# Order of HBM loads against quadrant swaps in a two-sample graph attention kernel

## The diff under test

Three things change. In SyncE's order the loads of the third and fourth part of wo go behind the fill of chunk 5's stack, the four residual loads of sample 0 behind `exchange(4)`, the stores of sample 0 further behind, and `exchange(6)` ahead of the stores of tiles 2 and 3. The plans of h, v and the output of sample 0 start later, by two or three, one to four, and three to six slots; the q and k tiles move by zero to six slots and are cut otherwise. The last two parts of wo are rounded at slots 77 and 78.

```diff
-QK_PLAN = {(0, 1): ((-3, (5, 5, 2), 0, 1), (-1, (2, 5, 5), 2, 3)),
-           (0, 2): ((2, (4, 4, 4), 5, 13), (4, (1, 4, 5, 2), 8, 14)),
-           (0, 3): ((9, (9, 3), 15, 26), (10, (1, 3, 2, 3, 3), 17, 27)),
-           (1, 0): ((31, (2, 3, 2, 3, 2), 36, 42), (35, (2, 0, 0, 2, 0, 0, 4, 4), 43, 44)),
-           (1, 1): ((51, (2, 2, 0, 2, 0, 0, 3, 3), 59, 60), (58, (1, 2, 3, 3, 3), 63, 63)),
-           (1, 2): ((63, (1, 3, 3, 2, 3), 68, 74), (67, (2, 0, 0, 2, 0, 0, 4, 4), 75, 76)),
-           (1, 3): ((83, (1, 0, 0, 2, 0, 0, 5, 4), 91, 92), (91, (3, 2, 3, 2, 2), 96, 96))}
-V_PLAN = {(1, 0): (22, (4, 0, 0, 5, 3), 27), (1, 1): (26, (1, 3, 2, 3, 2, 1), 32),
-          (1, 2): (42, (1, 2, 3, 3, 2, 1), 48), (1, 3): (47, (2, 3, 3, 3, 1), 52)}
-O_PLAN = {(0, 0): (75, (3, 2, 3, 3, 1), 80), (0, 1): (79, (1, 3, 2, 3, 3), 84),
-          (0, 2): (95, (1, 2, 3, 3, 3), 100), (0, 3): (99, (1, 0, 0, 2, 0, 0, 4, 5), 107)}
+QK_PLAN = {(0, 1): ((-3, (6, 4, 2), 0, 1), (-1, (3, 4, 5), 2, 3)),
+           (0, 2): ((2, (5, 4, 3), 5, 13), (4, (2, 4, 5, 1), 8, 14)),
+           (0, 3): ((9, (9, 3), 16, 26), (10, (1, 3, 3, 3, 2), 18, 27)),
+           (1, 0): ((32, (1, 3, 3, 4, 0, 0, 1), 39, 42), (38, (1, 0, 1, 4, 5, 1), 44, 45)),
+           (1, 1): ((51, (1, 0, 0, 2, 0, 0, 5, 4), 59, 60), (59, (3, 3, 3, 2, 1), 64, 64)),
+           (1, 2): ((63, (2, 3, 2, 3, 2), 68, 75), (67, (3, 0, 0, 2, 0, 0, 5, 2), 75, 79)),
+           (1, 3): ((89, (2, 5, 2, 3), 93, 94), (92, (0, 3, 3, 3, 2, 1), 98, 98))}
+V_PLAN = {(1, 0): (26, (8, 4), 28), (1, 1): (28, (2, 3, 3, 2, 2), 33),
+          (1, 2): (43, (1, 3, 3, 3, 2), 48), (1, 3): (48, (3, 3, 2, 4), 52)}
+O_PLAN = {(0, 0): (80, (5, 4, 3), 84), (0, 1): (83, (5, 0, 0, 2, 0, 0, 4, 1), 91),
+          (0, 2): (98, (4, 5, 0, 0, 2, 0, 0, 1), 106), (0, 3): (105, (4, 4, 3, 1), 109)}
-HT_PLAN = ((17, 18, 19), (18, 19, 20), (19, 20, 21), (21, 22, 23))
+HT_PLAN = ((19, 20, 21), (20, 21, 22), (22, 23, 24), (23, 24, 25))
-ROUND_WO_AT = (53, 54, 61, 62)
+ROUND_WO_AT = (53, 54, 77, 78)
@@ SyncE @@
             fill_stack(1, 0)
-            load_wo(2)
-            load_wo(3)
             load_adj(1, 0)
             load_adj(1, 1)
             exchange(3)
             load_adj(1, 2)
             load_adj(1, 3)
             fill_stack(1, 1)
+            load_wo(2)
+            load_wo(3)
+            exchange(4)
             for nt in range(NT):
                 load_residual(0, nt)
-            exchange(4)
+            fill_stack(1, 2)
             store(0, 0)
+            exchange(5)
             store(0, 1)
-            fill_stack(1, 2)
-            exchange(5)
             fill_stack(1, 3)
+            load_residual(1, 0)
+            exchange(6)
             store(0, 2)
-            load_residual(1, 0)
+            store(0, 3)
             load_residual(1, 1)
-            store(0, 3)
-            exchange(6)
             load_residual(1, 2)
             load_residual(1, 3)
```

## What the kernel has to compute

```python
h = jnp.maximum(_layernorm(x, axis=-1), 0.0)
q, k, v = split_heads(h @ Wq.T), split_heads(h @ Wk.T), split_heads(h @ Wv.T)
bias = (adj + adj)[:, None]
a = jnp.einsum('bhnd,bhmd->bhnm', q, k) * D ** (-0.5) + bias
p = softmax(where(row_nonzero, a, -inf), axis=-1)       # nan -> 0
o = jnp.einsum('bhnm,bhmd->bhnd', p, v)                 # heads merged again
out = x + o @ Wo.T
```

## Where the time went without the edit

| what | value |
|---|---|
| median of 2 runs | 249.82 us (243.56 and 256.08) |
| the profiled execution's own time | 246.13 us |
| its span on the slowest core | 244.3 us |
| spans of the 8 cores | 235.2 to 244.3 us |
| TensorE busy | 212.2 us (87%) |
| VectorE busy | 169.9 us (70%) |
| ScalarE busy | 154.5 us (63%) |
| DMA, share of 16 engines | 69.1%, 39.86 MB |
| chain that ended last: TensorE / SyncE's queue / VectorE / DMA | 46% / 18% / 15% / 9% |
| granted TensorE clock in the slices of 6.1 us | 0.9 or more in all but four: 0.5 from 67 us, 0.5 from 134 us, 0.8 from 141 us, 0.7 from 208 us |
| TensorE busy, slices from 128 and 134 us | 50% and 20% |
| VectorE busy, slices from 37 to 67 us, and from 67 us | 80 to 90%, and 30% |

### One profiled run, no edit

The page is one execution under the profiler, slowest core; times in us unless marked ns, Lnnn a source line. Parts: engine busy times, 40 slices in busy tenths (PEclk is TensorE's granted clock), DMA queues, the critical chain, the costliest instruction groups (busy, mean ns, idle before and its releaser), DMA issues.

```text
span 244.3 us, 4600 instructions; the slowest of 8 cores (235.2 to 244.3 us)
## 1 busy us (share of the span) xinstructions
PE 212.2 (87%) x1478; PEld 158.3 (65%) x1478; DVE 169.9 (70%) x438; ACT 154.5 (63%) x361; POOL 65.1 (27%) x73
## 2 busy tenths in 40 slices
PE   7999999966589999999895299969998878698995
PEld 7888888744357865885674157745785556376774
DVE  3860059998937789769864298769867987249463
ACT  2456177578726986988797058746885697358520
POOL 3437341171005211605273008010531201003010
PEclk9999999999959999999999589999999999799999
DMA  6975997798602976878999968957987979300013
GB/s 150 350 233 139 234 244 160 164 212 203 154 3 64 213 177 152 190 160 205 216 161 206 170 162 223 214 121 187 212 197 174 221 210 213 101 0 4 0 46 129
DMA packets 19127, 40.15 MB, mean 164 GB/s; under 512 B 4000, under 2 KB 4256, under 8 KB 18976
## 3 DMA queue, kind: packets, MB, share of 16 engines
q1 hardware_dynamic: 19104, 39.86, 69.1%
HBM read 10.49 MB, written 2.10 MB: 52 GB/s over the span
## 4 chain that ended last, share of the span: by engine, by line
PE 46%; SPq 18%; DVE 15%; DMA 9%; issue 8%; ACT 2%; POOLq 0%; POOL 0%; DVEq 0%; ACTq 0%
SPq L401 14%; PE proj_ps L488 14%; PE o_ps L637 11%; DMA swapped<-turned 9%; PE s_ps L592 6%; DVE ring L733 6%; PE t_ps L600 5%; DVE turned L746 5%; SPq L414 3%; PE o_ps L646 3%; PE s_ps L567 2%; PE s_ps L488 1%; PE t_ps L610 1%; DVE stats L688 1%; PE s_ps L506 1%
## 5 line engine op out<-in xcount | busy, mean ns | idle before, releaser
L896 ACT ACTIVATE ring<-ring,neg_max 128x512 f32<-128x512 f32 x128 | 92.0, 719 | 39.2 <-DVE neg_max L733 38.9
L733 DVE CUSTOM_DVE_ANT_0 ring<-s_ps,adj_sb 128x512 f32<-128x512 f32 x128 | 83.9, 677 | 18.8 <-PE s_ps L592 16.9
L592 PE MATMUL s_ps<-qk_stack 96*128 96x512 f32 x128 | 58.0, 466 | 3.6 <-DVE neg_max L733 3.2
L600 PE MATMUL t_ps<-ident,ring 128*128 128x128 f32 x288 | 43.4, 274 | 4.0 <-ACT pT L902 3.5
L746 DVE STREAM_TRANSPOSE turned<-ring 128x512 f32<-128x512 f32 x56 | 38.0, 698 | 10.9 <-DMA swapped<-turned 10.9
L600 PEld LDWEIGHTS t_ps<-ident,ring 128*128 128x128 f32 x288 | 34.8, 141 | 14.9 <-ACT ring L896 6.3
L592 PEld LDWEIGHTS s_ps<-qk_stack 96*128 96x128 f32 x128 | 23.7, 190 | 15.8 <-DVE neg_max L733 9.6
L751 DVE COPY pT<-t_ps 128x512 f32<-128x512 f32 x25 | 17.2, 690 | 17.8 <-PE t_ps L600 17.8
L902 ACT ACTIVATE pT<-t_ps 128x512 f32<-128x512 f32 x39 | 22.6, 580 | 2.8 <-PE t_ps L600 2.8
L896 ACT ACTIVATION_READ_ACCUMULATOR ring<-ring,neg_max 128x1 f32 x128 | 24.1, 188 | 0.0
L996 POOL TENSOR_TENSOR r_row<-r_small 128x512 f32<-128x512 f32 (+2 forms) x10 | 8.8, 884 | 53.2 <-DVE r_small L768 53.2
(11 more groups left out here) (113 smaller groups left out, 367.8 us busy)
## 6 DMA issues: line engine op xcount, KB each, us to landing
swapped<-turned SPq DMA_DIRECT2D x112, 128.0 KB, 2.4
qk_stack<-qk_parts SPq DMA_DIRECT2D x96, 128.0 KB, 2.4
rows<-in_x SPq DMA_DIRECT2D x8, 256.0 KB, 6.6
adj_sb<-in_adj SPq DMA_DIRECT2D x8, 256.0 KB, 9.4
v_first<-in_x SPq DMA_DIRECT2D x8, 256.0 KB, 3.9
out<-v_first SPq DMA_DIRECT2D x7, 256.0 KB, 2.1
turned<-in_wv SPq DMA_DIRECT2D x1, 1024.0 KB, 8.9
wo_stage<-in_wo SPq DMA_DIRECT2D x4, 256.0 KB, 7.8
```

The costliest lines, as they stand in the source:

```text
L592: nc.tensor.matmul(s_ps[:, g % (AHEAD + 1), :], stack[:, 0, j, nt * P:(nt + 1) * P], stack[:, 1, j, :], start=True, stop=True).then_inc(sc ...
L600: mm = nc.tensor.transpose(t_bank("p", g)[:, m * P:(m + 1) * P], ring[:, g % RING, m * P:(m + 1) * P], ident[:, :])
L733: nc.vector.tensor_tensor_reduce(ring[:, g % RING, :], s_ps[:, g % (AHEAD + 1), :], adj_sb[:, nt, :], -2.0, 3e38, ALU.add, ALU.min, neg_ma ...
L896: nc.scalar.activation(ring[:, g % RING, :], ring[:, g % RING, :], ACT.Exp, bias=neg_max[:, g % UNITS:g % UNITS + 1], scale=-1.0, accum_ou ...
```

## Measured

Faster: a run takes 4.1% less time than it did.

The changed kernel takes 236.58 us (median of 11 runs) against 246.75 us (median of 10 runs) for the kernel before. The ratio is 0.959, with a 95% interval of 0.953 to 0.964: 10.2 us less. The ratios leave out executions in which the cores of one die ran longer at a lower granted clock, and the medians may hold some of them. The profiled execution's span on the slowest core is 234.9 us against 244.3 us.

What follows compares the result with a forecast made beforehand. Bound by a dependence ring: swaps must land before TensorE weighs and VectorE refills the turned tile. Terms 3.9, 2.9, 1.6 and 1.7 us made 10.1; about 2 coming back left 8 off 246.1: 238 us, range 232 to 245.

Steps and rivals of the forecast that it cites:

- The fourth swap, 3.9 us by queued bytes plus 1.6 us for slow weighing: Fourth quadrant swap: two of four 256 KB loads ahead removed, half of 7.7 us lateness; 32 matmuls no longer at half clock.
- The fifth swap, 2.9 us for the residual loads: Fifth quadrant swap, landing 5.30 us after its last issue: all four residual loads leave its front, saving 2.9 us.
- The v tile near 68 us: First v tile of sample 1: TensorE's 3.4 us wait for VectorE's split of h mostly goes; half counted, 1.7 us.
- The stores: Output stores: no gain counted; named only as possibly waiting ahead of the sixth swap and the last stack fill.
- way to the slower side: Second sample: later output tiles make stores wait, opening two holes of about 7 us; 253 us; slower by over 2%: 0.04.
- Two us coming back: About 2 us of the gain return as smaller waits, from SyncE's 18.5 us issuing per chunk and output tiles crowding later slots.

## Afterwards

### Why the prediction was right, and in which steps it was not

The forecast was 238 us from 246.1 us, a gain of 8 us with a range of 232 to 245 us. The measured 236.58 us lies in it. Only half of the main cause was in its sum.

**The main cause.** SyncE issues every DMA in order, and the quadrant swaps gate both TensorE and VectorE; the gain is that swaps now start sooner and land sooner. It has two parts of about the same size. One was moving the stores of sample 0 and the last stack fills so that no store's wait stands ahead of a ready swap: with that part alone in the kernel before, the time fell by 6.1 us (ratio 0.975, 0.970 to 0.981), and in the changed kernel TensorE's idle time and slow weighing at the sixth and seventh swap fell by 4.7 us. The seventh swap had been held for 2.4 us on SyncE, and TensorE rested 3.5 us before it and then ran at half clock. The other part was taking HBM loads off the fourth swap and residual loads off the fifth, where idle time and slow weighing fell by 5.3 us together. With the two wo loads alone put back ahead of the fourth swap, the changed kernel lost 3.5 us. With the four residual loads alone put back ahead of the fifth, it lost 6.2 us, because with the wo loads that had been moved there 1.5 MB then stood ahead of that swap. And this part pays only with the output tiles moved to later slots: with the HBM loads moved alone in the kernel before the ratio was 0.998, and with the output tiles alone put back the changed kernel lost 5.2 us.

**The fourth swap, 3.9 us by queued bytes plus 1.6 us for slow weighing: right in kind, a little too large.** TensorE's idle time before that weighing fell from 3.7 to 0.7 us and the 32 matmuls from 3.4 to 1.9 us (medians of the cores), 4.5 us in all, and undoing the wo loads cost 3.5 us. The 3.9 us were read from the one slowest core, where the swap landed 9.5 us behind the end of its last issue; on the other seven it was 4.0 to 6.6 us. Half of the queued bytes gone took more than half of the lateness away, 5.5 to 2.4 us as medians. The step left out a condition: this gain could be kept only because the output tiles had been moved to later slots. With the HBM loads moved in the kernel before and its output tiles at their old slots, the time was 246.44 us, no gain at all, since the first output tile waited for the late parts of wo and for its residual rows. With the output tiles alone put back in the changed kernel, 5.2 us were lost, a part of it because the last part of wo is now rounded later. The prediction had counted those tiles as a burden.

**The fifth swap, 2.9 us for the residual loads: wrong.** "All residual loads leave the fifth swap" was true, but the diff puts two wo loads in their place, and the sum didn't count them. The swap landed 5.0 us behind its last issue instead of 4.5 us, and TensorE's idle time there went from 2.3 to 2.1 us. Only the clock, at full speed behind it, gave 0.7 us. With the two wo loads left out the swap landed 1.8 us behind its last issue.

**The v tile near 68 us, where TensorE waited for VectorE's split of h, 1.7 us: not borne out.** The wait did fall, from 3.4 to 0.8 us. But with the plans of h, v and the early q and k tiles as before, the changed kernel took 236.67 us, 0.3 us more and inside the interval; the runs would not resolve 1.4 us either. The step took the end of a wait for the end of the work behind it. The split of h had been moved too and ended 3.8 us later (71.6 us against 67.8 us), TensorE still had the v tiles to make behind it, and its granted clock from 53 to 85 us was 0.84 instead of 0.95. The slots behind them started 0.5 us earlier (slot 32, medians of the cores). How much the clock and how much the moved matmuls took back is not separated.

**The stores, 0 us in the sum: a term as large as the largest was missing.** The prediction named the stores only as a danger, in its way to the slower side. The profile had what was needed: SyncE waited 5.5 us for the addition of the second output tile, ahead of a stack fill and the sixth swap, and 2.7 us for that of the fourth, and its timeline showed this store at 196.60 us with the seventh swap right behind it at 197.04 us. As medians of the cores the two swaps were held for 1.8 and 2.4 us after their blocks were turned. What the order put ahead of those two swaps was not compared with when their blocks were turned.

**Two us coming back: not found as such.** The four terms summed to 10.1 us and were cut to 8. The terms for the fifth swap and the v tile, 4.6 us between them, hardly came, and were made up for by the 4.7 us of the sixth and seventh swap, which is why the total came out close to 10.2 us; that was luck. The danger that was named, two new holes of 7 us in the second sample behind waiting stores, did not appear: the longest wait of TensorE for a swap is 2.1 us on the slowest core. In small it did: the later output tiles leave the seventh swap held for 1.3 us and TensorE idle for 1.2 us before it, where it is 0.0 and 0.2 us with those tiles at their old slots.

### What to carry to other kernels

Where one engine issues all transfers in order, compare for each transfer that gates an engine two times: when its data is ready and when it is issued, and then when it is issued and when it lands. Here the first gap was something ahead of it in program order that waits, and the second what was queued ahead of it. A load moved off one gating transfer lands ahead of the next, so follow it there; and it makes something late, so its consumers must move with it. Here the loads' new place brought nothing (ratio 0.998) without the consumers' new slots.

### What the runs showed of the hardware that was not expected

A backlog in the DMA queues lasts for the length of a swap. SyncE issues the 16 parts of a swap, 2 MB, in 9.9 us, about 210 GB/s, and the kernel after moves little more than that over the 25 us from 145 us; the second row is the middle of the fifth swap's issue on the same, slowest core (window, length, busy us of each engine, granted clock, DMA share, GB/s):

```profile
145.00:170.00 25.00, 20.43 (x140) 14.87 (x140) 16.85 (x45) 15.61 (x37) 6.72 (x6) 0.93 0.97 213
```

```profile
141.00:147.00 6.00, 2.55 (x18) 1.84 (x17) 3.46 (x11) 5.00 (x13) 2.77 (x3) 1.00 0.96 169
```

In these 6 us this core moved 169 GB/s with the DMA engines busy for 96% of the time, and the other seven cores 195 to 220 GB/s. On this core the swap landed 7.5 us behind the end of its last issue, and on the others 4.2 to 5.8 us. So by these rates what is queued ahead when a swap begins is not worked off before its last part. With the changed kernel's order, 0, 0.5 and 1.5 MB of HBM loads ahead of the fifth swap gave landings 1.8, 5.0 and 8.8 us behind the last issue. The bytes alone don't set it: in the kernel before, 1 MB ahead of the fifth swap gave 4.5 us and 1 MB ahead of the fourth 5.5 us, and 1 MB ahead of the fourth gave 7.7 us with the wo loads put back in the changed kernel. Why the last two differ is open. A pause clears the backlog: with the wo loads put back, SyncE is idle for 8.5 us between the stack fill and the fifth swap (136.5 to 145.0 us), and it lands 1.8 us behind its last issue. A stack fill right ahead doesn't bring one: with the late wo loads left out it is 1.8 us as well. In the Trainium skill, "DMA: Bandwidth & Descriptors", section "Queues, rings and completion order", it stands that each DMA engine takes descriptors in ring order; the trace agrees, since loads issued behind a swap left it at 1.8 us.

That lateness costs twice. Behind the fourth swap the 32 matmuls took 3.6 us after 5.3 us of idle time (wo loads put back) and 1.9 us after 0.7 us (the kernel after), at a granted clock of 0.59 and 1.00 over the 7 us from 134 us.
